# Reading back sorted message rows: packed column numbers, a third block of lag, and 1024-row transfers

**Trace summary.** How to read it: one execution, slowest core, us unless ns; L and a number is a source line. 1 busy time by engine, 2 the same in 40 slices (tenths; PEclk the granted TensorE clock), 3 DMA queues, 4 the chain that set the end, 5 groups by cost and what they waited for, 6 DMA issues and landing times. The chain is left out here.

```text
span 8994.6 us, 165062 instructions
## 1 busy us (share of the span) xinstructions
PE 6838.9 (76%) x39312; PEld 5322.2 (59%) x39312; DVE 5025.3 (56%) x13644; ACT 1795.2 (20%) x5149; POOL 5985.1 (67%) x6303
## 2 busy tenths in 40 slices
PE   2766667676777777776777788886773899999997
PEld 2666566565555454454555577775662677777776
DVE  6445545455666666664222256654445567677666
ACT  1111111111222121222222222220002122222221
POOL 3777777776777777775777777772001777777774
PEclk7555555555767777777777799996665555555555
DMA  6344444443333333332222255553444333333332
GB/s 195 122 142 132 137 142 127 142 133 96 88 85 90 85 89 89 85 90 81 82 84 83 83 152 162 164 155 99 109 107 128 91 92 92 90 92 90 93 91 63
DMA packets 886407, 979.31 MB, mean 109 GB/s; under 512 B 139646, under 2 KB 711216, under 8 KB 886063
## 3 DMA queue, kind: packets, MB, share of 16 engines
q1 hardware_dynamic: 592437, 482.50, 18.3%
q0 software_dynamic: 200960, 418.41, 17.4%
q10 hardware_dynamic: 92794, 76.22, 2.8%
HBM read 649.26 MB, written 333.71 MB: 109 GB/s over the span
## 5 line engine op out<-in xcount | busy, mean ns | idle before, releaser
L2160 POOL DMA_INDIRECT soft_rows<-proj,soft_slot x1564 | 1501.1, 960 | 1269.5 <-ACT soft_slot L2181 823.6
L755 POOL DMA_INDIRECT L_rows<-H,L_slot x1568 | 1487.5, 949 | 613.3 <-issue 601.4
L1575 POOL DMA_INDIRECT sorted<-msg_out,msg_idx x1564 | 1497.9, 958 | 494.3 <-issue 451.4
L1029 POOL DMA_INDIRECT L_rows<-H,L_slot x1568 | 1484.6, 947 | 479.6 <-issue 437.7
L893 PE MATMUL L_sum<-L_onehot,L_rows 128*128 128x64 f32 x3136 | 705.9, 400 | 590.6 <-DMA L_rows<-H,L_slot 564.0
L1664 PEld LDWEIGHTS msg_ps_msg<-msg_hb,msg_lhs 128*128 128x128 f32 x6272 | 944.2, 238 | 194.1 <-issue 193.5
L893 PEld LDWEIGHTS L_sum<-L_onehot,L_rows 128*128 128x128 f32 x3136 | 648.6, 306 | 653.2 <-issue 497.5
L1619 DVE SCALAR_TENSOR_TENSOR msg_lhs<-msg_dst_sp,msg_node,msg_ps_c 128x512 f32<-128x512 f32 x784 | 550.6, 744 | 864.2 <-ACT msg_dst_sp L1588 805.0
L1664 PE MATMUL msg_ps_msg<-msg_hb,msg_lhs 128*128 128x128 f32 x6272 | 1031.7, 332 | 0.3 <-DVE msg_lhs L1619 0.3
L1673 PE MATMUL msg_ps_sum<-msg_back,msg_lo_hot 128*128 128x128 f32 x3936 | 699.0, 339 | 180.2 <-DVE sums_r L1639 154.1
L2289 PE MATMUL soft_ps_sum<-soft_onehot,soft_x 128*128 128x64 f32 x3136 | 752.2, 422 | 85.1 <-DVE sums_b L2406 82.4
(11 more groups left out here) (394 smaller groups left out, 11283.3 us busy)
## 6 DMA issues: line engine op xcount, KB each, us to landing
sorted<-L_zeros SPq DMA_DIRECT2D x394, 330.0 KB
msg_back<-sorted SPq DMA_DIRECT2D x492, 264.0 KB
L_rows<-H,L_slot POOLq DMA_INDIRECT x3136
msg_hb<-HB SPq DMA_DIRECT2D x392, 128.0 KB
soft_at_in<-in_edge_attr_dram SPq DMA_DIRECT2D x195, 256.0 KB
HB<-L_prod ACTq DMA_DIRECT2D x49, 512.0 KB, 3.0
sorted<-msg_out,msg_idx POOLq DMA_INDIRECT x1564
soft_rows<-proj,soft_slot POOLq DMA_INDIRECT x1564
```

Of the source, the lines that this page charges most:

```text
L755: pool.indirect_dma_start(rows[:, k, j, :], None, t["H0"], bass.IndirectOffsetOnAxis(ap=slot[:, k, j:j + 1], axis=0)).then_inc(gathered[k] ...
L1029: pool.indirect_dma_start(rows[:, k, j, :], None, t["H1"], bass.IndirectOffsetOnAxis(ap=slot[:, k, j:j + 1], axis=0)).then_inc(gathered[k] ...
L1575: pool.indirect_dma_start(t["sorted"], bass.IndirectOffsetOnAxis(ap=idx[:, s, j:j + 1], axis=0), out[:, s, j, :], None, **({} if w is None ...
L2160: pool.indirect_dma_start(rows[:, s % SC, j, :], None, t["proj"], bass.IndirectOffsetOnAxis(ap=slot[:, s, j:j + 1], axis=0)).then_inc(gath ...
```

**Old kernel.**

| what | value |
|---|---|
| time, median of 3 (lowest to highest) | 9007.82 us (8993.05 to 9013.69) |
| the profiled execution: its time; its span | 8996.33 us; 8994.6 us |
| busy: PE, PEld, DVE, ACT, POOL | 76%, 59%, 56%, 20%, 67% |
| `relation_phase` from its first VectorE instruction (L1602) to its last (L1639) | 4144.9 to 6742.6 us |
| first and last one-hot `msg_lo_hot` (L1630) | 5197.7 and 6737.3 us |
| clearing `sums_r` (L1602) at the phase's start | 10832 ns, once |
| granted TensorE clock, 5500 to 6000 us; 6300 to 6500 us | 0.93; 0.66 |
| DMA share and rate, 6300 to 6500 us | 0.44, 108 GB/s |
| a scatter, L1575 | 1564 in the kernel, 958 ns of GpSimd each |

**Computes.**

```python
# third layer; edge_index = stack([src, dst]), x is 12500 x 128
row, col = edge_index[0], edge_index[1]
deg = segment_sum(ones, row);  deg_inv = where(deg > 0, rsqrt(max(deg, 1)), 0)
norm = deg_inv[row] * deg_inv[col]
c_e = comps[edge_type]                              # 4 numbers per edge
hj_b = c_e[:, :, None] * x[col][:, None, :]
msg = einsum('ebd,bdf->ef', hj_b, bases) * alpha[edge_type] * norm[:, None]
out = segment_sum(msg, row)                         # rows arrive in dst order, are wanted in src order
```

**Patch.**

- Columns are stored as bin numbers, three to a value (base 128). One `value_load` on VectorE's sequencer now serves three units; shift, mask and multiplication on registers unpack it. It stands ahead of `find_own`, in two of every three blocks.
- `gain` follows three blocks behind `find_own`, not two.
- A transfer from `sorted` brings 1024 rows (two blocks) into one of three buffers of twice the size; it waits for `total` of the two blocks that used the buffer before, so six blocks of buffers exist.
- `sums_r` is cleared between the first and second part of the scatters, not at the start of the phase, and it is 128 x 128 columns wide (101 x 128 before).

```diff
@@ sum_gcn_phase, vector
-                link(v.tensor_scalar(col_of[:, k, :], ps_h2[0:1, 0:NU], float(HI) - 0.5, 2.0 * P, ALU.is_gt, ALU.mult))
-                link(v.scalar_tensor_tensor(col_of[:, k, :], ps_h2[0:1, 0:NU], float(P), col_of[:, k, :], ALU.mult, ALU.add))
-                link(v.tensor_copy(t["unit_col"][0:1, own], col_of[:, k, :]))
+                link(v.tensor_scalar(col_of[:, k, :], ps_h2[0:1, 0:NU], float(HI) - 0.5, 2.0, ALU.is_gt, ALU.mult))
+                link(v.tensor_tensor(col_of[:, k, :], col_of[:, k, :], ps_h2[0:1, 0:NU], ALU.add))
+                for c in (1, 0):
+                    link(v.scalar_tensor_tensor(each[:, :, c], each[:, :, c + 1], float(P), each[:, :, c], ALU.mult, ALU.add))
+                link(v.tensor_copy(t["unit_col"][0:1, own], each[:, :, 0]))
@@ relation_phase
-        back, lo_hot = sb("back", [P, R3, 4, WR]), sb("lo_hot", [P, R3, 4, P])
+        back, lo_hot = sb("back", [P, R3, 8, WR]), sb("lo_hot", [P, R3, 4, P])
             def return_rows(i, q):
-                b = i * BQ + q
-                sp.wait_ge(totalled, b + 1)
-                sp.nop(nofuse=True)
-                sp.dma_start(back[:, q % R3, :, :], tiles_of(t["sorted"], b * 4, 4)).then_inc(returned[q % R3], 16)
+                if q % 2 == 0:
+                    b = i * BQ + q
+                    sp.wait_ge(totalled, b + 2)
+                    sp.nop(nofuse=True)
+                    sp.dma_start(back[:, q // 2, :, :], tiles_of(t["sorted"], b * 4, 8)).then_inc(returned[q // 2], 16)
@@ vector
-            link(v.memset(acc, 0.0), False)
+            cols = {}
+
+            def clear_sums(turns, k):
+                if k < 2:
+                    v.memset(acc, 0.0).then_inc(prep, 1)
+                    v.wait_ge(prep, link.n + 1)
             def find_own(i, q):
-                v.wait_ge(returned[q % R3], (i * (BQ // R3) + q // R3) * 16 + 16)
-                v.wait_ge(totalled, b + 1)
-                own, columns = bcast(back[:, q % R3, :, F], 2, P), bcast(ps_columns[:, 0:P], 1, 4)
+                v.wait_ge(returned[q // 2], i * 16 + 16)
+                v.wait_ge(totalled, b + 1 + BQ - R3)
+                own, columns = bcast(back[:, q // 2, q % 2 * 4:q % 2 * 4 + 4, F], 2, P), bcast(ps_columns[:, 0:P], 1, 4)
+            def find_columns(i, q):
+                for k in range(2 * q, 2 * q + 2):
+                    if k % 3 == 0:
+                        three = v.value_load(t["unit_col"][0:1, ds(i * (2 * BQ // 3) + k // 3, 1)], min_val=0, max_val=P * P * P - 1)
+                        for c in range(3):
+                            cols[k + c] = ((three >> (7 * c)) & (P - 1)) * P
             def gain(i, q):
-                    at = v.value_load(t["unit_col"][0:1, ds(b * 2 + u, 1)], min_val=0, max_val=(S.NT + 2) * P)
-                    v.wait_ge(totalled, b + 1 + R3)
+                    at = cols.pop(2 * q + u)
+                    v.wait_ge(totalled, b + 1 + BQ)
-            with_blocks(v, S, t, [(0, make_lhs)], [(0, find_own), (2, gain)])
+            with_blocks(v, S, t, [(0, make_lhs)], [(3, find_columns), (0, find_own), (3, gain)], after=clear_sums)
@@ tensor
-            pe.sem_inc(totalled, R3)
+            pe.sem_inc(totalled, BQ)
-                    mm = pe.matmul(ps_sum[q % R2][:, k // 2 * P:(k // 2 + 1) * P], lo_hot[:, q % R3, k, :], back[:, q % R3, k, 0:F],
+                    mm = pe.matmul(ps_sum[q % R2][:, k // 2 * P:(k // 2 + 1) * P], lo_hot[:, q % R3, k, :], back[:, q // 2, q % 2 * 4 + k, 0:F],
@@ build_program
-        t["unit_col"] = own("unit_col", [1, S.FIRST_UNIT[1] + max(S.SETS) * BQ * 2], I32)
+        t["unit_col"] = own("unit_col", [1, (S.FIRST_UNIT[1] + max(S.SETS) * BQ * 2) // 3], I32)
-            with nc.sbuf_tensor("sums_r", [P, (S.NT + 3) * F], F32) as big:
+            with nc.sbuf_tensor("sums_r", [P, P * F], F32) as big:
```

More of the change, by code:

```diff
@@ L1144, in _ @@
             for k in range(2):
-                own = slice(S.FIRST_UNIT[k], S.FIRST_UNIT[k] + NU)
+                own = slice(S.FIRST_UNIT[k] // 3, S.FIRST_UNIT[k] // 3 + NU // 3)
+                each = col_of[:, k, :].rearrange("a (n c) -> a n c", c=3)
                 v.tensor_scalar(reached[0:HI, :], unit_row[0:HI, :], ends[0:HI, k:k + 1], None, ALU.is_ge).then_inc(planned, 1)
                 v.wait_ge(planned, 4 + 2 * k)
-                link(v.tensor_scalar(col_of[:, k, :], ps_h2[0:1, 0:NU], float(HI) - 0.5, 2.0 * P, ALU.is_gt, ALU.mult))
-                link(v.scalar_tensor_tensor(col_of[:, k, :], ps_h2[0:1, 0:NU], float(P), col_of[:, k, :], ALU.mult, ALU.add))
-                link(v.tensor_copy(t["unit_col"][0:1, own], col_of[:, k, :]))
+                link(v.tensor_scalar(col_of[:, k, :], ps_h2[0:1, 0:NU], float(HI) - 0.5, 2.0, ALU.is_gt, ALU.mult))
[3 more added lines that the diff above has]
+                link(v.tensor_copy(t["unit_col"][0:1, own], each[:, :, 0]))
             v.wait_ge(consts, 7)
```

**Forecast.** GpSimd bounds the scatter stretch; a three-block ring bounds the 240 blocks alone. 240 x (2.63 - 2.25) = 91 us, plus 5 us for clearing later: 9007.8 - 96 = 8912 us, range 8845 to 8985.

**Outcome.** Run time went down by 1.5%.

The changed kernel took 8863.72 us (median of 4 runs, 8859.87 to 8870.29), the kernel before 9002.33 us beside it. The ratio is 0.9846, 95% interval 0.9829 to 0.9863: 138.6 us less.

The account below looks back on a forecast made before the run.

Parts of the forecast that it names:

- scatters set the pace while they run: Scatter stretch: GpSimd issues 635 scatters in 800 us, one in 1.26 us, so faster blocks buy nothing there.
- a ring of one-hot, additions, total and load: 240 blocks alone: no engine is full; the next load reuses the buffer, only three blocks fit; six mostly free the load.
- packing pays: Blocks alone: after, two blocks in three carry one lookup plus unpacking, ahead of the one-hot; no separate saving given.
- a lookup costs about 0.9 us: VectorE, blocks alone: additions start 0.93 us apart though each takes 0.29, so a lookup costs about 0.9 us.
- a block with a lookup and unpacking would take VectorE 2.45 us: VectorE after the change, blocks alone: 2.45 us in two blocks of three, 1.45 in the third, 2.1 on average.
- The margin of 0.15 us: Blocks alone: VectorE and TensorE both near 2.1 us, neither ever quite full, so 2.25 us a block expected.
- TensorE's total at the lower clock, 2.08 us, would be a floor: Blocks alone, after the change: TensorE at the lower clock needs at least 2.08 us a block.
- a block before took 2.63 us: Stretch of 240 blocks alone, before the change: about 630 us, or 2.63 us a block.
- its 2.25 us: Blocks alone, after the change: 2.25 us a block in place of 2.63, 91 us less over 240 blocks.
- clearing the sums later gives 5 us: Phase start: clearing costs 10.8 us; moved to the drain between the two parts it should hide, credited about 5 us.
- The way to the other side: Uncovered lookup and register operations cost 1.9 us, long transfers delay `msg_hb` loads: 2.65 us a block, 9040 us; slower 0.05.

**Why the prediction was right, and where its sizes were off.**

The forecast was 8912 us, 96 us less than 9007.8; it came out at 8863.7 us, 138.6 us less than the 9002.3 beside it, inside the range of 8845 to 8985. **The main cause of the gain: in the stretch in which 240 blocks run alone, after the last scatter, a block fell from 2.47 to 1.90 us, so that the stretch took 466.8 us in place of 600.2.** Somewhat over half comes from deeper buffers (77.7 us as the only change), the rest from fewer column lookups on VectorE's sequencer (some 60 us).

- *That scatters set the pace while they run, so that faster blocks buy nothing there:* right. The stretch of scatters gained nothing and even lost: GpSimd issued 625 scatters in 800 us after and 635 before, and from first to last scatter it took 1989.9 us in place of 1974.0.
- *That a ring of one-hot, additions, total and load, with three blocks of buffers in it, set the pace of the blocks alone:* right. Transfers of 1024 rows with buffers for six blocks, as the only change, gave 77.7 us (ratio 0.9915), and VectorE's wait for rows vanished. Six buffers of 512 rows gave the same 0.9914, so it is the depth and not the size of a transfer. The Trainium skill's "DMA: Bandwidth & Descriptors", section "Bandwidth", advises large transfers for a higher rate; here doubling them from 264 to 528 KB made no difference by itself.
- *That packing pays:* right, and worth some 60 us. With six blocks of buffers, a lag of three and the sums cleared at the start, the ratio was 0.9913 with one lookup a unit and 0.9847 with the packing.
- *That a lookup costs about 0.9 us, because two additions start 0.93 us apart:* too much. Without a lookup between them they still start 0.57 us apart, so one adds 0.36.
- *That a block with a lookup and unpacking would take VectorE 2.45 us and one without 1.45, 2.1 on average:* mis-sized, and the term that made the forecast too small. Measured are 2.03 and 1.31 us: a lookup with its unpacking costs 0.72 us where the forecast had 1.0 (and named 1.2 in another place). Not in the forecast is the turn of the loop, which makes one distance in six 2.63 us; with it the average is 1.89 us, which is the block's time. The margin of 0.15 us that the forecast added to its average was right in size: 1.90 is 0.11 above the 1.79 of blocks within the loop.
- *That TensorE's total at the lower clock, 2.08 us, would be a floor:* wrong. The clock didn't stay: in 6200 to 6500 us the granted clock rose from 0.67 to 0.89 of 2.4 GHz, while TensorE's pauses before a total went from 1.00 us (81 of them) to 0.74 (127), and a total that stands by itself in the timeline took 1.16 us. The clock also belonged to the cause before. With two unused 128 x 128 f32 matmuls a block added to the kernel before, the clock went to 1.00, a block to 2.24 us, and the kernel became 49.6 us faster. The Trainium skill's "TensorE: Matmul & The Clock Gate", Part 1, says that activity releases a throttled state; this run agrees. With two matmuls of 17 rows x 512 bf16 in their place TensorE was busy all the time, by the profile, and its clock stayed at 0.50: busy time alone didn't release it.
- *That a block before took 2.63 us:* off, since the forecast let the stretch begin at 6110 us. Its first one-hot is at 6148.1 us; measured are 2.47 us. The saving a block was 0.57 us and not 0.38: 240 x 0.57 = 137 us beside the 133.4 by which the stretch got shorter. Here luck helped: the forecast had the block 0.16 us too slow before and 0.35 too slow after, and the two errors cancel in part. With the right 2.47 its 2.25 us would have given 240 x 0.22 = 53 us.
- *That clearing the sums later gives 5 us:* nothing came. The scatters began 11.2 us earlier and ended 4.7 us later. With the clearing put back to the start, the kernel took 8863.94 us, the same.
- *The lag of three blocks, to which the forecast gave no term:* no gain by itself (ratio 0.9913 with three blocks of lag, 0.9915 with two), and a loss beside the packing. While scatters run, TensorE then waits for additions before nearly every total, without packing too (145 times in 800 us). ScalarE's wait for landed scatters, which is slack, falls from 137.3 us before to 81.2 with the lag and to 4.1 with lag and packing. The engines that feed GpSimd need 5.1 us a group against its 5.05, and in the changed kernel GpSimd gets a hole of 1.9 us about every 133 us. With lookups behind the one-hot, two blocks of lag in place of three saved 26.5 us (8849.50 beside 8876.03), and there were no such holes. And with only three 512-row buffers, packing and lag made the kernel 3.25% slower (9294.84 us), since a turn of the ring then carries two blocks, not three: the lag needs the depth. That last cause is read from the waits; the lag without the packing was not run there.
- *The way to the other side, that lookup and unpacking cost 1.9 us and that long transfers hold up the scatters, for 9040 us:* neither came. They cost 0.72 us, and with 512-row transfers in the changed kernel GpSimd had the same holes (627 scatters in 800 us).

What stays open: why a lookup placed behind the one-hot gave nothing at a lag of three (ratio 0.9862). A longer wait for TensorE (32.5 us in 300, where it was 22.5) took the place of what was hidden, but what made it wasn't separated. Open too is what the packing is worth with only three buffers and a lag of two.

**What to carry to other kernels.**

When a stage takes longer than its busiest engine needs, follow one buffer around and count how many blocks a turn of the ring carries; a lag or a buffer changes that count, and a longer lag without more buffers can lower it (here packing and lag without the buffers lost 294 us). A scalar that a sequencer reads from SBUF for each small operation can cost more than the operation (0.36 us for a lookup beside an addition of 0.29), so read several at once. And measure such a cost against the same pair of operations without it: the distance of 0.93 us had 0.57 in it that stayed. Moving fixed work to an earlier or later place pays only if what bounds the stretch in between can keep the head start: the last scatter came at 6147.1 us with a lag of three, and at 6129.6 with a lag of two and the sums cleared in the same place.

**What the runs showed of the hardware that was not expected.**

- Busy time by itself did not raise TensorE's clock. With two matmuls of 17 rows x 512 columns in bf16 behind each total, it was busy 300 of 300 us and its clock was 0.50 (1.2 GHz); with two of 128 x 128 in f32 it was busy 215 of 300 us at a clock of 1.00 (2.4 GHz). The two differ in rows used, type and number of columns; which of these counts was not separated.
- Adding work made a kernel faster: 49.6 us, ratio 0.9942 (0.9925 to 0.9958), in a stretch whose granted clock went from 0.67 to 1.00.
- Halving the number of transfers and doubling their size at equal depth changed nothing: 8941.15 and 8942.34 us.
